# The products of k and v, one head at a time in two column tiles of TensorE's array

## The diff under test

Each head is multiplied for itself: a 128x64 weight tile of k against 65 columns (v of the head and a column of ones), the even head of a pair into PSUM partitions 0 to 63, the odd one into 64 to 127, that is, in the left and the right 64 columns of the array. The pairs then take 65 columns each, 4 pairs to a bank, in two banks. VectorE adds two banks of 260 columns instead of 387, 387 and 258. The bias is added in 64 columns a pair. At the end of a sequence `kv_apart` copies the two heads of each pair into the diagonal blocks of `kvd`, which GpSimd zeroed once. `zero_blocks` is gone from GpSimd's program.

```diff
-                for pr in range(8):
-                    off = (pr % 3) * 129
-                    last = e.matmul(PB[4 + pr // 3][:, off:off + 129], kk[r][:, pr * 128:(pr + 1) * 128],
-                                    vp[r][:, pr * 129:(pr + 1) * 129], start=(r == 0 and pr % 3 == 0),
-                                    stop=(r == 1 and (pr % 3 == 2 or pr == 7)))
+                for h in range(H):
+                    pr, a = divmod(h, 2)
+                    off = (pr % 4) * VW
+                    last = e.matmul(PB[4 + pr // 4][64 * a:64 * a + 64, off:off + VW],
+                                    kk[r][:, h * HD:(h + 1) * HD], vp[r][:, h * VW:(h + 1) * VW],
+                                    start=(r == 0 and pr % 4 == 0), stop=(r == 1 and pr % 4 == 3))
             last.then_inc(t_kv, 1)
...
-            for k, (bank, n) in enumerate(((p4, 387), (p5, 387), (p6, 258))):
-                dst = kva[:, 387 * k:387 * k + n]
+            for k, bank in enumerate((p4, p5)):
+                dst = kva[:, 4 * VW * k:4 * VW * (k + 1)]
...
-            col = pr * 129
-            e.scalar_tensor_tensor(kva[:, col:col + 128], bv_r[:, pr * 128:pr * 128 + 128],
-                                   kva[:, col + 128:col + 129], kva[:, col:col + 128],
+            col = pr * VW
+            e.scalar_tensor_tensor(kva[:, col:col + HD], bv_h[:, pr * HD:pr * HD + HD],
+                                   kva[:, col + HD:col + VW], kva[:, col:col + HD],
                                    op0=OP.mult, op1=OP.add).then_inc(v_kvb, 1)
...
+        def kv_apart(si):
+
+            e.wait_ge(v_kvb, 10 * si + 8)
+            e.wait_ge(g_con, 6)
+            if si:
+                e.wait_ge(t_kvt, 2)
+            for a in range(2):
+                e.tensor_copy(
+                    kvd[64 * a:64 * a + 64, :].rearrange("p (c b) -> p c b", b=128)[:, :, HD * a:HD * a + HD],
+                    kvacc[si][64 * a:64 * a + 64, :].rearrange("p (c b) -> p c b", b=VW)[:, :, 0:HD]
+                ).then_inc(v_kvb, 1)
...
-            for pr in range(8):
-                col = pr * 129
-                n = 16 * si + 2 * pr
-                if n:
-                    e.wait_ge(g_kvz, n)
-                e.memset(kva[0:64, col + 64:col + 128], 0.0).then_inc(g_kvz, 1)
-                e.wait_ge(g_kvz, n + 1)
-                e.memset(kva[64:128, col:col + 64], 0.0).then_inc(g_kvz, 1)
```

More of the change, by code:

```diff
@@ L68 @@
 NM = 16
+VW = HD + 1
+VPB = -(-H * VW * 4 // 32) * 32
 GAM_NEAR = 14
@@ L229, in build_program @@
     xS1, xS2, xS3, xS4 = (m[f"xS{i}"] for i in (1, 2, 3, 4))
-    m = stack(AT_KV, AT_RA, [("kv0", [128, 8 * 129], F32), ("kv1", [128, 8 * 129], F32)])
-    kvacc = two(m, "kv")
+    m = stack(AT_KV, AT_RA, [("kv0", [128, H // 2 * VW], F32), ("kv1", [128, H // 2 * VW], F32),
+                             ("kvd", [128, D], F32)])
+    kvacc, kvd = two(m, "kv"), m["kvd"]
     def x_hi(w, i):
@@ L250, in build_program @@
     m = stack(AT_RA, SB_END, [("kk0", [128, D], F32), ("kk1", [128, D], F32),
-                              ("vp0", [128, 8 * 129], F32), ("vp1", [128, 8 * 129], F32),
+                              ("vp0", [128, H * VW], F32), ("vp1", [128, H * VW], F32),
                               ("bk_r", [128, D], F32), ("u2k", [128, 512], F32), ("u3k", [128, 512], F32),
@@ L261, in build_program @@
     qout = [m["qout0"]]
-    at_wsl = AT_RA + 8192 + 8256 + 4096 + 8192 + 128 + 320
-    m = stack(AT_RA + 8192 + 8256 + 4096, at_wsl, [("wkq120", [128, 2, 512], F32), ("wkq121", [128, 2, 512], F32)])
+    at_wsl = AT_RA + 8192 + 2 * VPB + 4096 + 8192 + 128 + 320
+    m = stack(AT_RA + 8192 + 2 * VPB + 4096, at_wsl, [("wkq120", [128, 2, 512], F32), ("wkq121", [128, 2, 512], F32)])
     wbuf["k", 0, "q12"], wbuf["k", 1, "q12"] = m["wkq120"], m["wkq121"]
@@ L282, in build_program @@
            stack(at_wsl + 20480, SB_END, [("gsl2", [128, D], F32)])["gsl2"]]
-    m = stack(at_wsl + 8192 + 1024 + 4096, SB_END, [("bv_r", [128, D], F32), ("qout1", [128, 8, 512], F8)])
-    bv_r = m["bv_r"]
+    m = stack(at_wsl + 8192 + 1024 + 4096, SB_END, [("bv_h", [128, 512], F32), ("qout1", [128, 8, 512], F8)])
+    bv_h = m["bv_h"]
     qout.append(m["qout1"])
@@ L410, in build_program @@
     d_oa, d_ob = mks("d_oa", 2), mks("d_ob", 2)
-    g_con, g_kvz, g_qc, g_xt, g_res = mk("g_con"), mk("g_kvz"), mk("g_qc"), mk("g_xt"), mk("g_res")
+    g_con, g_qc, g_xt, g_res = mk("g_con"), mk("g_qc"), mk("g_xt"), mk("g_res")
     t_k, t_x, t_kv, t_gam, t_kst = mk("t_k"), mk("t_x"), mk("t_kv"), mk("t_gam"), mk("t_kst")
@@ L665, in sync_program @@
                     e.wait_ge(d_wos[b], 16 * NP // 2)
-                e.dma_start(out=bv_r[:], in_=bvd[None, :].broadcast_to([128, D])).then_inc(d_bkvq, 16)
+                for h in range(2):
+                    e.dma_start(out=bv_h[64 * h:64 * h + 64, :].rearrange("p (a b) -> p a b", b=HD),
+                                in_=bvd.rearrange("(o a h b) -> o a h b", o=1, h=2, b=HD)[:, :, h, :].broadcast_to(
+                                    [64, H // 2, HD])).then_inc(d_bkvq, 16)
                 e.wait_ge(d_gam, 32)
@@ L698, in sync_program @@
         load_wo(0, range(2))
-        e.wait_ge(v_kvb, 16)
+        e.wait_ge(v_kvb, 18)
         e.wait_ge(g_qc, 4 * NJ)
@@ L802, in blocks @@
                 if w == 1 and k == 0:
-                    e.wait_ge(v_kva, 3)
+                    e.wait_ge(v_kva, 2)
                 s = W_SLOT[n]
@@ L851, in v_product @@
                 e.wait_ge(s_v11, n_v11(m - 1))
-                e.wait_ge(v_kva, 3 * m)
+                e.wait_ge(v_kva, 2 * m)
             elif i == 1 and m > 2:
@@ L896, in kv @@
             for r in range(2):
-                for pr in range(8):
-                    off = (pr % 3) * 129
-                    last = e.matmul(PB[4 + pr // 3][:, off:off + 129], kk[r][:, pr * 128:(pr + 1) * 128],
-                                    vp[r][:, pr * 129:(pr + 1) * 129], start=(r == 0 and pr % 3 == 0),
-                                    stop=(r == 1 and (pr % 3 == 2 or pr == 7)))
+                for h in range(H):
[4 more added lines that the diff above has]
+                                    start=(r == 0 and pr % 4 == 0), stop=(r == 1 and pr % 4 == 3))
             last.then_inc(t_kv, 1)
         def k_sums(si):
-            e.wait_ge(v_kva, 24 * (si + 1))
+            e.wait_ge(v_kva, 16 * (si + 1))
             e.wait_ge(v_ve, n_ve(NS * (si + 1) - 1, 5))
@@ L910, in k_sums @@
                 e.wait_ge(v_bmx, 2)
-            e.transpose(p7[0:8, 0:128], kvacc[si][:].rearrange("p (a b) -> p a b", b=129)[:, :, 128],
+            e.transpose(p7[0:8, 0:128], kvacc[si][:].rearrange("p (a b) -> p a b", b=VW)[:, :, HD],
                         ident[:]).then_inc(t_kst, 1)
         def kv_transposed(si, banks):
-            e.wait_ge(g_kvz, 16 * (si + 1))
+            e.wait_ge(v_kvb, 10 * (si + 1))
             if si == 0:
-                e.wait_ge(v_kva, 3 * NM)
+                e.wait_ge(v_kva, 2 * NM)
                 e.wait_ge(v_ksr, 2)
@@ L925, in kv_transposed @@
                     last = e.transpose(banks[rr][:, k * 128:(k + 1) * 128],
-                                       kvacc[si][:, pr * 129:pr * 129 + 128], ident[:])
+                                       kvd[:, pr * 128:pr * 128 + 128], ident[:])
                 last.then_inc(t_kvt, 1)
@@ L1264, in v_heads @@
         def v_heads(r, h):
-            return vp[r][:].rearrange("p (a b) -> p a b", b=129)[:, 4 * h:4 * h + 4, 0:128]
+            return vp[r][:].rearrange("p (a b) -> p a b", b=VW)[:, 8 * h:8 * h + 8, 0:HD]
         def v_c11(m):
@@ L1269, in v_c11 @@
             e.wait_ge(t_kv, m)
-            e.activation(v_heads(1, 0), p4[:, :].rearrange("p (a b) -> p a b", b=128), AF.Identity).then_inc(s_v11, 1)
+            e.activation(v_heads(1, 0), p4[:, :].rearrange("p (a b) -> p a b", b=HD), AF.Identity).then_inc(s_v11, 1)
         def v_block(m, k):
@@ L1276, in v_block @@
                 e.wait_ge(t_kv, m)
-            e.activation(v_heads(1 - k % 2, k // 2), PB[4 + k][:, :].rearrange("p (a b) -> p a b", b=128),
+            e.activation(v_heads(1 - k % 2, k // 2), PB[4 + k][:, :].rearrange("p (a b) -> p a b", b=HD),
                          AF.Identity).then_inc(s_v11, 1)
@@ L1786, in side @@
                 kv_bias(0, slot)
+                if slot == 7:
+                    kv_apart(0)
             for k in Q1_STEPS.get((m, slot), ()):
@@ L1845, in vh @@
         def vh(r, h):
-            return vp[r][:].rearrange("p (a b) -> p a b", b=129)[:, 4 * h:4 * h + 4, 0:128]
+            return vp[r][:].rearrange("p (a b) -> p a b", b=VW)[:, 8 * h:8 * h + 8, 0:HD]
         def vq(a):
-            return a[:].rearrange("p (a b) -> p a b", b=128)
+            return a[:].rearrange("p (a b) -> p a b", b=HD)
         def v_u2(m):
@@ L1877, in kv_add @@
             e.wait_ge(t_kv, m + 1)
-            for k, (bank, n) in enumerate(((p4, 387), (p5, 387), (p6, 258))):
-                dst = kva[:, 387 * k:387 * k + n]
```

(32 more changed lines are left out.)

## What the kernel has to compute

```python
EMBED_DIM, NUM_HEADS, HEAD_DIM = 1024, 16, 64          # x: (16, 2048, 1024) float32
q_kern = exp(q - max(q, axis=-1)); k_kern = exp(k - max(k, axis=-1))
kv = jnp.einsum('bhsd,bhse->bhde', k_kern, v)
k_sum = jnp.sum(k_kern, axis=2)
denom = jnp.einsum('bhqd,bhd->bhq', q_kern, k_sum) + 1e-06
y = jnp.einsum('bhqd,bhde->bhqe', q_kern, kv) / denom[..., None]
# y @ Wo.T + bo, residual + layernorm; then a feed-forward of ternary W1, W2
# (1024 -> 4096 -> 1024, relu), residual + layernorm
```

## The kernel as it stood

| | |
|---|---|
| time of 3 runs, slowest core | 2957.01, 2959.45 and 3546.49 us; median 2959.45 us |
| profiled execution: span of the slowest core | 2954.5 us (cores 2945.6 to 2954.5 us) |
| PE busy | 2911.8 us (99%) |
| DVE busy | 2116.0 us (72%) |
| ACT busy | 901.7 us (31%) |
| POOL busy | 507.6 us (17%) |
| share of PE in the chain that ended last | 93% |
| share of line 899 (the products of k and v) in that chain | 2% |
| steps of k and v: 60 to 680 us | PE busy 615.50, DVE busy 492.54 us of 620.00 |

### Profiler output for the unedited kernel

How to read it: one execution, slowest core, us unless ns; L and a number is a source line. 1 busy time by engine, 2 the same in 40 slices (tenths; PEclk the granted TensorE clock), 3 DMA queues, 4 the chain that set the end, 5 groups by cost and what they waited for, 6 DMA issues and landing times.

```text
span 2954.5 us, 48862 instructions; the slowest of 8 cores (2945.6 to 2954.5 us)
## 1 busy us (share of the span) xinstructions
PE 2911.8 (99%) x17496; PEld 1728.0 (58%) x17496; DVE 2116.0 (72%) x2677; ACT 901.7 (31%) x1531; POOL 507.6 (17%) x473
## 2 busy tenths in 40 slices
PE   8999999999999999999999999999999999999998
PEld 4455555444444544556888888888854444444443
DVE  7876688888877767766666666665557767676773
ACT  4444201102433342335443344333312111111112
POOL 0011033321211111211111111111121212121211
PEclk9999999999999999999999999999999999999999
DMA  6577633355333333326444534542652433333331
GB/s 202 170 235 221 207 105 117 105 172 152 100 120 103 114 114 92 109 79 197 168 155 156 164 116 153 170 152 92 216 196 100 157 114 143 117 140 127 130 128 43
DMA packets 175453, 417.38 MB, mean 141 GB/s; under 512 B 12448, under 2 KB 94384, under 8 KB 165232
## 3 DMA queue, kind: packets, MB, share of 16 engines
q1 hardware_dynamic: 135024, 266.65, 28.8%
q0 software_dynamic: 40192, 147.61, 14.2%
HBM read 270.55 MB, written 143.66 MB: 140 GB/s over the span
## 4 chain that ended last, share of the span: by engine, by line
PE 93%; DVE 3%; issue 2%; DMA 1%; ACT 0%; DVEq 0%; SPq 0%; POOL 0%; ACTq 0%; POOLq 0%
PE p L1050 13%; PE p L1052 13%; PE p L1095 13%; PE p L1096 13%; PE p L824 9%; PE p L827 9%; PE p L826 9%; PE p L899 2%; PE p L992 2%; PE p L995 2%; PE p L997 2%; PE p L994 2%; PE p L996 2%; PE p L993 2%; PE p L1007 1%
## 5 line engine op out<-in xcount | busy, mean ns | idle before, releaser
L1050 PE MATMUL p<-boph,w1s 128*128 128x256 bf16 x3584 | 782.9, 273 | 0.8 <-DVE st L2060 0.5
L1052 PE MATMUL p<-bopl,w1s 128*128 128x256 f16 x3584 | 782.9, 273 | 0.0
L1050 PEld LDWEIGHTS p<-boph,w1s 128*128 128x128 fp8e4 x3584 | 350.6, 98 | 42.7 <-issue 2.1
L1052 PEld LDWEIGHTS p<-bopl,w1s 128*128 128x128 fp8e4 x3584 | 350.7, 98 | 40.6
L1095 PE MATMUL p<-w2b,fS 128*128 128x512 fp8e4 x768 | 292.0, 380 | 2.3 <-DVE rb L2211 2.3
L1096 PE MATMUL p<-w2b,lS 128*128 128x512 fp8e4 x768 | 292.0, 380 | 0.0
L1095 PE MATMUL p<-w2b,fA 128*128 128x512 fp8e4 x512 | 194.0, 379 | 0.0
L1096 PE MATMUL p<-w2b,lA 128*128 128x512 fp8e4 x512 | 194.0, 379 | 0.0
L2067 DVE TENSOR_TENSOR lA<-fA 128x2048 f16<-128x2048 f32 x48 | 137.6, 2867 | 60.9 <-DMA fA<-hd 60.9
L2067 DVE TENSOR_TENSOR lS<-fS 128x2048 f16<-128x2048 f32 x64 | 171.5, 2679 | 4.8
L827 PE MATMUL p<-wqT_,xlo 128*128 128x512 bf16 x448 | 170.6, 381 | 0.0
(11 more groups left out here) (332 smaller groups left out, 5911.9 us busy)
## 6 DMA issues: line engine op xcount, KB each, us to landing
hd<-st POOLq DMA_DIRECT2D x128, 512.0 KB, 5.8
fA<-hd SPq DMA_DIRECT2D x64, 1024.0 KB, 7.1
gsl<-w1r SPq DMA_DIRECT2D x32, 512.0 KB, 5.0
gsl<-w2r SPq DMA_DIRECT2D x32, 512.0 KB, 5.7
wsl<-w1r SPq DMA_DIRECT2D x32, 512.0 KB, 4.5
xt<-xtm SPq DMA_DIRECT2D x32, 512.0 KB, 3.4
x1bd<-x POOLq DMA_DIRECT2D x32, 512.0 KB, 3.4
x1td<-x1T POOLq DMA_DIRECT2D x32, 512.0 KB, 4.3
```

What stands on the lines that cost most here:

```text
L1050: e.matmul(bank[:, 0:256], w1s[:, j, i, c, :], boph[g % 2][:, i, c, :], start=(not adds and c == 0), stop=False, skip_group_check=adds)
L1052: last = e.matmul(bank[:, 0:256], w1s[:, j, i, c, :], bopl[g % 2][:, i, c, :], start=False, stop=(c == 3), skip_group_check=adds)
```

## On the chip

Change in run time: -0.55%.

The changed kernel takes 2942.53 us (median of 5 runs) where the kernel before took 2959.45 us. The ratio is 0.9945, with a 95% interval of 0.9927 to 0.9962: 16.9 us less, at a forecast of 22 us less. The medians hold a few runs that were disturbed in the clock; the ratio leaves those out. The profiled execution has spans of 2928.3 to 2940.8 us over the cores.

What follows compares the result with a forecast made beforehand. TensorE was taken to bound the kernel where the change acts. 16 blocks at 1.55 us saved gave 2959 - 25 = 2934 us, shaded to 2937 us for weight loads; range 2926 to 2968 us.

Steps and rivals of the forecast that it cites:

- two column tiles stream at the same time: Products of k and v: with even and odd heads alternating, a block falls from 3.57 us to some 2.0 us.
- The transitions: Each block of products: 0.2 us for going into and out of the divided array, within the some 2.0 us.
- all 16 blocks lie on the path: TensorE's blocks of products: all 16 on the path, 57 us or 1.9% of the time; saving 16 x 1.55 = 25 us.
- the shading: Whole time: forecast raised from 2934 to 2937 us for weight loads, of which there are twice as many.
- The strongest way to the other side: Weight loads of the two tiles follow one another or no longer hide: 64 x 0.09 us, block 5.8 us, kernel 2995 us.
- VectorE, the bias, the zeros: Smaller additions (some 0.5 us a step), cheaper bias, two new pairs of copies: 0 to 2 us; GpSimd's zeros off the path.

## Looking back

### Why the prediction was right, and a little too high in its gain

**The main cause of the outcome: two column tiles stream at the same time.** The forecast took it that the matmuls of even and odd heads would run together and the block of products of k and v fall from 3.57 to some 2.0 us. It fell to 2.02 us. In the changed kernel the matmuls start in pairs, most of them 6 to 8 ns apart, and a pair follows a pair by 58 ns. With the same 64 matmuls ordered so that neighbours fall in the same tile, they follow one another by 58 ns each, the block took 3.34 us and the kernel 2959.75 us, no faster than before (ratio 1.0019, 0.9985 to 1.0053). So two tiles give two matmuls in the time of one, and the gain is owed to the order of the heads: the smaller tiles and the compact sums by themselves show no gain in the whole time, and with all even heads of a block ahead of all odd ones a step was even 0.24 us longer than before. The Trainium skill, "TensorEngine Tiling (Array Packing)", Key Properties, says that different tiles can work in parallel, and its table under Theoretical Speedup gives up to 2x where a dimension is 64 or less: the trace agrees, with 58 ns a pair against 58 ns a single one.

**The transitions.** 0.2 us were allowed in a block of 2.0 us for going into and out of the divided array. Of that kind the trace shows, against the kernel before: 0.09 us more on the way in, first to second pair 0.11 instead of 0.06 us, 0.15 instead of 0.11 us on the way out, and 0.01 us behind it; 0.19 us in all. The same page of the Trainium skill, Key Properties, says that a change of tiling mode drains the engine; these gaps are what that would look like, and they are small, but no run here tells a drain from another reason. But what lies outside the 2.02 us was not in the sum: a step is 1.45 us shorter, not 1.55 us. Over 16 blocks that is 1.6 us.

**The step that failed: "all 16 blocks lie on the path", 16 times the full saving.** The forecast took TensorE to be the bound in all these steps and its waits for VectorE to be next to nothing. That holds from the eighth block on, where the whole 1.45 us a step arrive, but not ahead of it, where some 4.6 of 10.2 us are missing. Two things stand behind that:

- From the second block of products to the third, VectorE was already the limit before: TensorE waited 1.0 us for it to read k out of its bank. With the shorter block it waits 2.45 us, on all eight cores, so all the 1.45 us of this step go into the wait. On four cores the granted clock fell behind this pause to the lower level for eight matmuls, which cost 1.69 us more. On these cores the distance from block to block grew from 40.99 to 42.68 us although the block in it was 1.55 us shorter.
- In the five steps from the third to the eighth block TensorE had no wait before, but ScalarE had little to spare: 2.35 us at the one eviction that was looked at. ScalarE works in order, and between its evictions stand 64 slabs of W1 and W2 whose absolute values it sums, of which two are in flight at a time. The slabs did not come faster (ScalarE waited 94.7 us for them on core 4, where it had waited 98.2 us), so ScalarE emptied a bank late, and TensorE waited for it up to 1.6 us at a time on core 4. These steps gave 5.29 us instead of 7.25 us on the median core, all of it on two cores and 2.2 us on the worst. With nearly every slab loaded in an eighth of its columns, which leaves most of the weights out of the sums, all eight cores got the full 7.25 us, and the kernel took 2936.29 us; the same edit in the kernel before changed neither these steps nor the whole time (2959.83 us, ratio 0.9999).

With the thin slabs in both kernels some 2.1 of the 4.6 us are still missing, in the first two steps, where the wait for VectorE stays (1.4 to 1.5 us). So late slabs account for about 2.5 us, the fall of the clock included, which goes away with them. Of the 2.1 us half falls between the second and the third block, into the wait for VectorE; the other half falls between the first and the second, where the cores differ by up to 4 us, and its cause stays open. No run took work from VectorE to see what that brings. Leaving half of the products out of the kernel before, with no tiles at all, gained 1.78 us a step from the eighth block on and lost 5 us in the same early steps, by the same waits and the same fall of the clock behind them.

Together: 16 x 1.55 = 24.8 us were summed, 1.6 us went to the transitions and some 4.6 us to these waits, which leaves 18.6 us; 16.9 us were measured. The remaining 1.7 us are within the interval of the ratio, which spans 11 to 22 us.

**Where the shading was right for a wrong reason.** 3 us were taken off for weight loads, of which there are twice as many. They cost nothing that the trace shows: two loads of 64 columns start every 58 ns in the changed kernel, in step with the matmuls. The shade happened to cover part of what the waits took, so that the forecast time came 5.5 us under the measured one and not 8.5 us: that much is luck.

**The strongest way to the other side did not come.** It said that loads of the two tiles would follow one another or no longer hide, with 5.8 us a block and 2995 us. The 0.09 us a load in it stand in no row. Even with one tile at a time a block took 3.34 us (three changes of tile) or 3.71 us (one change), with a load every 58 ns, so the loads hide in either order. A load of 64 columns lasts 138 ns, one of 128 columns 192 ns, both far more than the distance of their starts: the duration of a load in the profile is no measure of the loader's pace. Whether load or stream sets the 58 ns inside one tile was not told apart.

**VectorE, the bias, the zeros.** Put at 0 to 2 us, they gave nothing that shows: from the ninth block on every step is shorter by just the 1.45 us that the block explains. The step before that, in which the bias of the first sequence is added, gave 0.2 us more, and why was not settled. VectorE's additions shrank by 0.68 us a step, where some 0.5 us were estimated. The time of VectorE's part alone was not measured by a run of its own.

### What to carry to other kernels

Where a product needs only the diagonal blocks of a pair, column tiles can nearly halve its time (3.57 to 2.02 us here), but only if matmuls of different tiles alternate; grouping them by tile gives nearly all of it back. Before multiplying a saving by the number of steps, look in every step for the engine that comes next. Where the bound engine already waits for another one, a saving ahead of the wait may only make it longer, as between the second and the third block here. Where it has none, see how long before TensorE wants it a bank is read out, and what the evicting engine waits for in between: in-order engines that mix evictions with other work or with slowly loaded data are the place to look. Leaving as much work out of the old kernel as the change would save prices all this without writing the change.

### What the runs showed that I had not expected

- At a change of column tile, without any alternation, three matmuls of the next tile start 2 to 6 ns behind three of the tile before. Three such changes a block were worth 0.53 us against a strict sequence of 3.72 us from first to last start (an estimate from the distances inside a tile); one was worth 0.17 us.
- Two float32 streams of 65 columns into the two halves of the array do not slow each other: 58 ns a pair, 58 ns a single one. The full array needed 112 ns for 129 columns, less than twice as much.
- Cores that had been alike to 0.01 us from block 3 to block 8 (199.16 to 199.17 us) spread over 5 us (191.9 to 197.0 us) once late slabs, and not TensorE alone, set the pace.
- A step that became shorter made some cores slower: behind a pause of 2.45 us, where it had been 1.0 us, the granted clock fell to the lower level on four of eight cores, and eight matmuls took 0.43 us each from start to start instead of 0.22 us. Behind the pause of 1.4 to 1.5 us of the kernel with thin slabs it fell on none.
